# Step rows and diagonal selects for the causal mask, a second issuer for output weights, and a reordered second layer norm

## The edit

The mask matmul goes. Keys and queries get 31 more contraction rows (97 to 127), the first score matmul uses all 128: step row s has 1 in the queries below position 16 s and -2^100 in the keys from 16 s on, which masks all but the 16 x 16 blocks on the diagonal. GpSimd then sets the entries after the query in each diagonal 128 x 128 block of the exponentials to zero, for two heads at a time, and `sums` waits for it. The step rows of `qh` are copied again in each batch. ScalarE's queue issues the loads of `wo_g` and `wv_g` in place of SyncE's. The transpose of the last tile of the second layer norm, the latents, the norms and the latents' transposes are placed anew.

```diff
-DVE_AFTER = {0: 4, 1: 5}
+DVE_AFTER = {0: 5}
...
-FFN_NEXT = [("F", 0), ("F", 1), ("N", 0), ("T", 0), ("F", 2), ("N", 1), ("X", 0), ("F", 3), ("N", 2), ("Y", 0),
+FFN_NEXT = [("F", 0), ("F", 1), ("N", 0), ("F", 2), ("T", 0), ("N", 1), ("F", 3), ("X", 0), ("N", 2), ("Y", 0),
...
+    def stairs(pool, bb):
...
+        pool.tensor_copy(qh[QD:P, :, :], k_lo[QD:P, :].unsqueeze(1).broadcast_to((P - QD, HG, S))).then_inc(stair_done, 1)
+        pool.wait_ge(stair_done, bb + 1)
...
         @block.sync
...
-                    if first and g + 1 < G:
-                        sp.wait_ge(gw_used, ONE + g + 1)
-                        load_g(g + 1)
...
         @block.gpsimd
...
+            def past(b, g, p, kc):
+
+                u = b * G + g
+                pool.wait_ge(e_done, u * N_S + p * (N_S // 2) + S_END[kc] - N_S // 2)
+                alone(pool)
+                edge = p_of(kc, 2 * p, 2)[:, :, 0:P]
+                pool.affine_select(out=edge, in_=edge, compare_op=ALU.is_ge, fill=0.0, base=0,
+                                   pattern=[[0, 2], [1, P]], channel_multiplier=-1).then_inc(sel_done, 1)
+
             def batch(b, with_next, first):
                 for g in range(G):
+                    for kc in range(TC):
+                        past(b, g, 0, kc)
                     if g + 1 < G:
                         q_low(b, g + 1, 0)
+                    past(b, g, 1, 0)
                     if g + 2 < G:
-                        for which in range(2):
-                            q_sums(b, g + 2, which)
+                        q_sums(b, g + 2, 0)
+                    past(b, g, 1, 1)
+                    if g + 2 < G:
+                        q_sums(b, g + 2, 1)
+                    past(b, g, 1, 2)
+                    past(b, g, 1, 3)
                     if g + 1 < G:
                         q_low(b, g + 1, 1)
-                for t in range(3):
+                for t in range(TC if with_next else TC - 1):
                     low(pool, b, t)
+                if with_next:
+                    stairs(pool, b + 1)
+                    alone(pool)
...
         @block.scalar
...
+                            if g + 1 < G:
+                                load_g(g + 1)
...
                 for t in range(TC):
+                    if with_next and t == TC - 1:
+                        act.wait_ge(x2_done, ONE + (b + 1) * TC)
+                        act_latents(act, b + 1, 4)
...
         @block.tensor
...
-                pe.matmul(o, k_hi[0:QD + 1, k], qh[0:QD + 1, h0:h0 + nh, kc * P:], start=True, stop=False)
-                pe.matmul(ps_of(kc, nh, bank)[:, :, 0:P], mask[:, S - P:S],
-                          ident_b[:].unsqueeze(1).broadcast_to((P, nh, P)), start=False, stop=False)
+                pe.matmul(o, k_hi[:, k], qh[:, h0:h0 + nh, kc * P:], start=True, stop=False)
...
             def sums(b, g, kc):
                 u = b * G + g
-                pe.wait_ge(e_done, u * N_S + S_END[kc])
+                pe.wait_ge(sel_done, (2 * u + 1) * TC + kc + 1)
...
+                rows_t(2)
                 if with_next:
                     pe.wait_ge(x2_done, ONE + b * TC + 2)
                     pe_latents(pe, b + 1, 4)
-                rows_t(2)
+                    rows_t(3)
...
                 gate_up(0, 6, slice(0, S // 2))
-                rows_t(3)
                 if with_next:
                     pe.wait_ge(qa_done, b + 2)
+                else:
+                    rows_t(3)
...
         @block.vector
...
-                dve.wait_ge(h2lo_done, b * TC + 3)
-                low(dve, b, 3)
+                if with_next:
+                    pieces[4]()
+                else:
+                    dve.wait_ge(h2lo_done, b * TC + 3)
+                    low(dve, b, 3)
```

More of the change, by code:

```diff
@@ L29 @@
 NEG = -3.0e38
+BLOCK = S // 32
+N_STEP = S // BLOCK - 1
 EPS_LN, EPS_RMS, EPS_BIT = 1e-5, 1e-6, 1e-5
@@ L101, in adaln_block @@
     ones, _ = place("ones", (P, KVR))
-    ident_b, _ = place("ident_b", (P, P), BF16)
     mask, _ = place("mask", (P, S), BF16)
@@ L213, in adaln_block @@
     su_modall = sem("su_modall")
+    su_stair = sem("su_stair")
     waits_passed = sem("waits_passed")
@@ L255, in adaln_block @@
     e_done = sem("e_done")
+    sel_done = sem("sel_done")
+    stair_done = sem("stair_done")
     sum_done = sem("sum_done")
@@ L437, in ternary_up @@
         dve.scalar_tensor_tensor(w, raw, bit[:, 19:20], under, ALU.is_gt, ALU.subtract).then_inc(up_tern, 1)
+    def stairs(pool, bb):
+        if type(bb) is int and bb == 0:
+            pool.wait_ge(tra_done, KC)
+        else:
+            pool.wait_ge(trc_done, bb * TC)
+            alone(pool)
+            pool.wait_ge(h2lo_done, bb * TC)
+            alone(pool)
+        pool.tensor_copy(qh[QD:P, :, :], k_lo[QD:P, :].unsqueeze(1).broadcast_to((P - QD, HG, S))).then_inc(stair_done, 1)
+        pool.wait_ge(stair_done, bb + 1)
     with nc.Block() as block:
@@ L491, in _ @@
             pool.wait_ge(su_one, 1)
+            keys, steps = k_hi[QD:P, :].bitcast(F32), k_lo[QD:P, :].bitcast(F32)
+            pool.memset(keys, -2.0 ** 100).then_inc(su_stair, 1)
+            pool.memset(steps, 1.0).then_inc(su_stair, 1)
+            pool.wait_ge(su_stair, 2)
+            pool.affine_select(out=k_hi[QD:P, :], in_=keys, compare_op=ALU.is_ge, fill=0.0, base=0,
+                               pattern=[[1, S]], channel_multiplier=-BLOCK).then_inc(su_stair, 1)
+            pool.affine_select(out=k_lo[QD:P, :], in_=steps, compare_op=ALU.is_ge, fill=0.0, base=-1,
+                               pattern=[[-1, S]], channel_multiplier=BLOCK).then_inc(su_stair, 1)
+            pool.wait_ge(su_stair, 4)
+            pool.affine_select(out=k_hi[QD:P, :], in_=keys, compare_op=ALU.is_ge, fill=0.0, base=BLOCK - 1,
+                               pattern=[[-1, S]], channel_multiplier=BLOCK).then_inc(su_stair, 1)
+            pool.wait_ge(su_stair, 5)
             pool.memset(k_hi[QD:QD + 1, :].bitcast(F32), 1.0).then_inc(su_one, 1)
             pool.wait_ge(su_one, 2)
-            pool.tensor_copy(ident_b[:], ident[:]).then_inc(su_one, 1)
-            pool.wait_ge(su_one, 3)
+            stairs(pool, 0)
         @block.scalar
@@ L557, in _ @@
             pe.wait_ge(su_id, 5)
-            pe.wait_ge(su_one, 3)
+            pe.wait_ge(su_one, 2)
             pe_rows(pe, 0, 0, 4)
@@ L710, in _ @@
         def _(sp):
-            def load_g(g):
-                sp.dma_start(wo_g[:], wo[:, g * HG:(g + 1) * HG, :]).then_inc(gw_in, 16)
-                sp.dma_start(wv_g[:], wv[:, g * HG:(g + 1) * HG, :]).then_inc(gw_in, 16)
             def spread(g, row, slot):
@@ L733, in load_m @@
                 alone(sp)
+                if type(g) is int and g == 0 and p == 0:
+                    sp.wait_ge(stair_done, b + 1)
+                    alone(sp)
                 sp.dma_start(qh[QD:QD + 1, 2 * p:2 * p + 2, :].bitcast(F32),
@@ L772, in batch @@
                     sp.dma_start(gm_sb[:], mod_dram[b + 1, 2 * D:3 * D].partition_broadcast(P)).then_inc(ga_in, 16)
-            load_g(0)
             load_q(0, 0)
@@ L835, in _, with load_g @@
             act.preload_act_table_set("natural_log_exp_and_others")
+            def load_g(g):
+                act.dma_start(wo_g[:], wo[:, g * HG:(g + 1) * HG, :]).then_inc(gw_in, 16)
+                act.dma_start(wv_g[:], wv[:, g * HG:(g + 1) * HG, :]).then_inc(gw_in, 16)
             def copy_abs(b, g, bank):
@@ L907, in batch @@
                     act.activation(h2_hi[:, :, cols], h2[:, :, cols], ACT.Copy).then_inc(h2hi_done, 1)
-                if with_next:
-                    act.wait_ge(x2_done, ONE + (b + 1) * TC)
-                    act_latents(act, b + 1, 4)
                 for kind, ic, pair, n in ffn_order(with_next):
@@ L936, in piece @@
                         max_row(bb, 0, p, pair + p)
+            load_g(0)
             for kind, i, pair, n in paired(START):
@@ L975, in scores @@
                     pe.wait_ge(lo_done, u * 2 + p + 1)
+                if i == 0 and g == 0:
+                    pe.wait_ge(stair_done, b + 1)
                 if i >= 3 or g > 0:
@@ L1181, in batch @@
                     gate_up(ic, pair, slice(S // 2 if ic < 2 else 0, S))
+            pe.wait_ge(su_stair, 5)
             for kind, i, pair, n in paired(START):
```

## The program it belongs to

```python
mod = (silu(c) @ wmod).reshape(4, 6, 1, 512)            # sa, ca, ga, sb, cb, gb
h = layernorm(x) * (1 + ca) + sa
q = rmsnorm(h @ wq_a.T, q_ln) @ wq_b.T                  # 32 heads, 64 plain + 64 rotary
ckv, k_pe = split(h @ wkv_a.T, [32])
k_nope, v = split(rmsnorm(ckv, kv_ln) @ wkv_b.T)
scores = einsum("bqhd,bkhd->bhqk", q_full, k_full) * scale
scores = where(causal, scores, finfo.min)
x = x + ga * (softmax(scores) @ v) @ wo.T
h = layernorm(x) * (1 + cb) + sb
x = x + gb * bitlinear(bitlinear(h, w_gate) * bitlinear(h, w_up), w_down)
```

## Where the time went without the edit

| | us |
|---|---|
| median of 3 runs | 1213.63 |
| lowest, highest | 1212.01, 1220.0 |
| the profiled execution's own time | 1204.5 |
| its span | 1202.4 |
| PE busy | 1095.8 (91%) |
| DVE busy | 646.1 (54%) |
| ACT busy | 460.0 (38%) |
| POOL busy | 270.6 (23%) |
| 384 mask matmuls, L982, busy | 96.8 |

### Profiler output for the unedited kernel

The page is one execution under the profiler, slowest core; times in us unless marked ns, Lnnn a source line. Parts: engine busy times, 40 slices in busy tenths (PEclk is TensorE's granted clock), DMA queues, the critical chain, the costliest instruction groups (busy, mean ns, idle before and its releaser), DMA issues.

```text
span 1202.4 us, 18658 instructions
## 1 busy us (share of the span) xinstructions
PE 1095.8 (91%) x6278; PEld 696.1 (58%) x6278; DVE 646.1 (54%) x1924; ACT 460.0 (38%) x847; POOL 270.6 (23%) x169
## 2 busy tenths in 40 slices
PE   7737989989879999999879999999879999999897
PEld 1624545545657655565667656565667655564585
DVE  3734565664456466654544466654644566652622
ACT  0532444543322355452322345552322345452321
POOL 1012322420102334330102234330102334230101
PEclk9756899999989999999989999999989999999999
DMA  9831443440001232321001232331001333211000
GB/s 355 274 90 27 85 107 64 84 125 29 9 10 18 71 54 36 46 63 36 10 9 19 73 54 29 52 63 37 10 9 19 78 46 46 36 28 36 10 1 35
DMA packets 33017, 68.63 MB, mean 57 GB/s; under 512 B 4532, under 2 KB 7604, under 8 KB 31828
## 3 DMA queue, kind: packets, MB, share of 16 engines
q1 hardware_dynamic: 32920, 67.39, 24.8%
HBM read 37.71 MB, written 4.24 MB: 35 GB/s over the span
## 4 chain that ended last, share of the span: by engine, by line
PE 59%; DVE 4%; ACT 2%; issue 2%; DMA 1%; POOL 0%; DVEq 0%; POOLq 0%; ACTq 0%; SPq 0%
PE ps L1138 11%; PE ps L1046 7%; PE ps L984 6%; PE ps L981 5%; PE ps L950 5%; PE ps L959 5%; PE ps L985 5%; PE ps L1161 5%; PE ps L991 5%; PE ps L998 3%; PE ps L982 2%; DMA qh<-mrow_sb 1%; PE ps L333 1%; PE ps L966 1%; DVE inter L1308 1%
## 5 line engine op out<-in xcount | busy, mean ns | idle before, releaser
L1213 DVE CUSTOM_DVE_ANT_0 ps<-ps,mask 128x512 f32<-128x512 f32 (+3 forms) x512 | 241.1, 516 | 168.4 <-PE ps L959 164.6
L864 ACT ACTIVATE pts<-ps 128x512 f32<-128x512 f32 (+2 forms) x384 | 198.2, 526 | 240.6 <-PE ps L985 238.1
L799 POOL TENSOR_TENSOR ql<-raw,qh 96x1024 fp32r<-96x1024 f32 x64 | 152.4, 2384 | 389.8 <-ACT qh L851 389.8
L981 PE MATMUL ps<-qh,k_hi 97*128 97x512 f32 (+2 forms) x384 | 176.3, 459 | 16.0 <-DMA qh<-mrow_sb 13.7
L984 PE MATMUL ps<-qh,k_lo 96*128 96x512 f32 (+2 forms) x384 | 172.6, 450 | 0.0
L959 PE MATMUL ps<-k_hi,qh 96*128 96x512 f32 (+3 forms) x512 | 128.0, 336 | 12.4 <-ACT qh L851 10.4
L985 PE MATMUL ps<-ql,k_hi 96*128 96x512 f32 (+2 forms) x384 | 138.9, 362 | 0.0
L959 PEld LDWEIGHTS ps<-k_hi,qh 96*128 96x128 f32 x512 | 88.0, 192 | 55.8 <-DVE mt L1213 28.2
L1046 PE MATMUL ps<-g_sb,ut_sb 128*128 128x512 f32 x256 | 112.8, 594 | 2.6 <-DVE ut_sb L1231 2.6
L950 PE MATMUL ps<-qnT,wq_sb 128*128 128x512 f32 x192 | 104.9, 638 | 6.4 <-PEq L440 5.4
L981 PEld LDWEIGHTS ps<-qh,k_hi 97*128 97x128 f32 x384 | 74.1, 193 | 50.5 <-issue 18.2
(11 more groups left out here) (149 smaller groups left out, 1611.4 us busy)
## 6 DMA issues: line engine op xcount, KB each, us to landing
raw<-st SPq DMA_DIRECT2D x96, 256.0 KB, 5.5
wo_g<-wo SPq DMA_DIRECT2D x8, 1024.0 KB, 8.5
x_sb<-x SPq DMA_DIRECT2D x4, 1024.0 KB, 6.2
x_res<-x SPq DMA_DIRECT2D x4, 1024.0 KB, 5.1
out<-ut_sb SPq DMA_DIRECT2D x16, 256.0 KB, 2.1
gate_raw<-wg SPq DMA_DIRECT2D x1, 2752.0 KB, 23.6
up_raw<-wu SPq DMA_DIRECT2D x1, 2752.0 KB, 13.6
down_raw<-wd SPq DMA_DIRECT2D x1, 2560.0 KB, 17.5
```

Source lines behind the costliest of these rows:

```text
L799: pool.tensor_tensor(ql[0:QD, h, :], raw[g % 2][0:QD, h, :], qh[0:QD, h, :].bitcast(F32), ALU.subtract).then_inc(lo_done, 1)
L864: act.activation(p_of(kc, h0, nh), ps_of(kc, nh, i % 3), ACT.Exp, scale=SCALE).then_inc(e_done, 1)
L981: pe.matmul(o, k_hi[0:QD + 1, k], qh[0:QD + 1, h0:h0 + nh, kc * P:], start=True, stop=False)
L1213: dve.tensor_tensor_reduce(ps[:, bank, off:off + n], ps[:, bank, off:off + n], mask[:, S - n:S], 1.0, NEG, ALU.add, ALU.max, mt[:, h * TC ...
```

## Forecast, written ahead of the run

TensorE, busy 91% of the span, was taken to bound the kernel. 1214 - 50 (mask matmuls) - 25 (hand-over) - 3 (weights' issuer) + 10 (selects) gives 1146; clock recovery made it 1140 us, range 1110 to 1172.

## On the chip

Change in run time: -3.7%.

| | before | after |
|---|---|---|
| median, us | 1213.49 | 1169.89 |
| lowest, highest, us | 1212.01, 1220.0 | 1164.64, 1174.46 |
| ratio, with its 95% interval | 1 | 0.9629 [0.9573, 0.9685] |
| the profiled execution's own time, us | 1204.5 | 1174.46 |
| its span, us | 1202.4 | 1172.6 |

What follows compares the result with a forecast made beforehand.

Steps and rivals of the forecast that it cites:

- the mask part: Attention: 50 us saved by removing mask matmuls and 3 us by ScalarE issuing weights, against 10 us charged for selects.
- the hand-over: Attention to feed-forward: new order removes TensorE waits of 3.06 and 6.46 us; 29 us over three batches, 25 counted.
- 384 mask matmuls leave TensorE's queue: Attention scores: each unit falls from 0.83 to 0.70 us, saving 0.13 us a unit, 50 us in all.
- so what leaves its queue shortens the run: Whole kernel, above all attention: TensorE, busy 91% of the span, is the bound, so removed work saves time.
- a little more: TensorE clock, which falls after the hand-over waits: its recovery takes the forecast from 1146 to 1140 us.
- The copy of the steps hides behind the feed-forward: Feed-forward, once a batch: copying the step rows was to be hidden there, with no time charged.
- The selects, 0.4 us each and 10 us in all: GpSimd in attention: selects of 256 elements delay row-sum matmuls by 0.2 to 0.5 us a group.
- The rival, selects of 2 us that make GpSimd the bound: Attention: 8 slow selects make GpSimd 24 us a group against 20; kernel near 1330 us; chance of slower 0.03.
- 31 more contraction rows cost nothing: Score matmuls: added rows lengthen the contraction, not the columns, so no time was charged.
- Weights issued by ScalarE, 3 us in the first batch: Batch 0: issuing output weights from ScalarE may return some 3 us.

## Review

### Why the prediction was right in sum and wrong in its main step

Forecast were 1140 us, with a range of 1110 to 1172; the kernel took 1169.89, ratio 0.9629 [0.9573, 0.9685]. Direction and range held, at the range's edge, but the gain came from another part than the forecast said. That was partly luck: the mask part (50 for the matmuls and 3 for the other issuer, less 10 for the selects) gave 6 us in place of 43, and the hand-over 37 in place of 25, so that two errors set off part of each other.

The main cause: the reordered hand-over between attention and feed-forward made the gain. Alone, with the mask matmuls kept, it took the kernel to 1175.82 us, 37 of the 44 us. Of the 50 us counted for the mask matmuls only 14 came (putting them back into the changed kernel took it from 1169.89 to 1184.08 us), and some 8 of these, within the width of the intervals, went to the selects, the step rows and the other issuer. TensorE, freed of the matmuls, waited at every group boundary but the last of each batch for a small DMA, the 4 KB of negated row maxima.

- **384 mask matmuls leave TensorE's queue, 0.13 us a unit, so 50 us off the path.** This is the step that failed. The size was right where the matmuls stood: a unit fell from 0.83 to 0.69 us, and a group's stretch from its first score to the transpose of the next row maxima from 14.94 to 13.49 us. The failed part was "so what leaves its queue shortens the run". The next group's first score needs the row maximum by DMA. Before, that way was just covered by TensorE's other work, 4.2 us in most groups; after, it took 5.1 to 6.4 us. The waits on it rose from 13.7 to 41.8 us, and the clock fell to its lower level behind some of them: 0.97 and 0.98 were granted in the second and third batch's attention, 1.00 before. The three attention stretches of batches 1 to 3 went from 479.6 to 476.7 us together.
- **Why that way got longer.** The 4 KB row maximum follows three DMAs that spread 768 KB of queries for a later group. The spreads are released by GpSimd, halfway through the group, and came only 0.18 us earlier, while the transpose came 1.45 us earlier; so the small transfer's first record started 3.4 us after the transpose in place of 2.1, as the spreads ended. With the query sums, which release the spreads, put first in GpSimd's order, and nothing but that order altered, the spreads were gone in time, the way was 4.2 us again, and the kernel took 1119.57 us. With the mask matmuls kept and the selects left out, that same order gave 1161.13 us: so the mask part is worth 42 us once the row maximum has a free way, near the 43 forecast for it.
- **The hand-over, 25 us.** Right in mechanism, short in size: 37 us. The waits of 3.06 and 6.46 us a batch (7.56 in the first) vanished, and the clock, of which only "a little more" had been counted, rose in the second and third batch's feed-forward stretches from 0.95 and 0.97 to 0.99 and 1.00.
- **The copy of the steps hides behind the feed-forward.** Not wholly: beside the copy of 1.9 us a small VectorE operation took 1.82 us in place of 0.17, and the first down projection then waited 1.2 to 1.4 us a batch, where it waited under 0.5 in the kernel before and with the hand-over alone.
- **The selects, 0.4 us each and 10 us in all.** The duration held (407 ns), the place did not. They were charged at the row sums, which waited 6.5 us for them in the whole run. One stands on GpSimd's queue ahead of the sums that release the spreads: with the mask matmuls put back beside the selects the spreads started 0.4 us later against the group's first score than without selects. With the mask matmuls kept, the selects, the step rows and the other issuer together added 8.3 us (1175.82 to 1184.08), about the width of the intervals, where 10 less 3 had been counted; no run has the selects alone.
- **The rival, selects of 2 us that make GpSimd the bound,** did not come about: a select took 407 ns, and GpSimd was busy 382.6 us of 1172.6. Its load before was 6.6 us a group in the second batch (52.93 us in eight groups), a little under the 8 that the rival had put.
- **31 more contraction rows cost nothing:** held, 0.69 us a unit of 128 rows.
- **Weights issued by ScalarE, 3 us in the first batch:** not tried alone; it stays open. The first batch's attention took 190.0 us before and 189.7 after.

Would another queue have helped? Issued from ScalarE's queue, the row maximum started 3.3 us after the transpose as well, and the kernel took 1177.55 us. The Trainium skill, in "Trainium Kernel Development and Optimization", section "Key Constraints", says that DMAs from the Sync, Scalar and GpSimd queues run on the same 16 DMA engines. By that rule the move could not take the spreads out of the way, and the trace agrees: 3.33 us against 3.38. The Trainium skill's page "DMA: Bandwidth & Descriptors", section "Queues, rings and completion order", adds that each DMA engine takes turns between queues but drains a whole packet before it switches. The traces can be read that way, as the small transfer started only when the spreads were ending, on either queue; they do not show the packets' bounds.

### What to carry to other kernels

An engine that is busy in 99% of a stretch may still stand beside a second chain of almost the same length. Before work is taken off it, list the transfers that it only just does not wait for (here the row maximum, covered by 4.2 us of other work), and ask what each one's start hangs on and whether that moves along with the rest. When a small, urgent DMA shares the engines with a bulk one, release the bulk one earlier; moving the small one to another queue bought nothing here.

### What the runs showed of the hardware that was not expected

- A 4 KB DMA had its first record 1.3 to 1.4 us after its issue where the 768 KB of spreads ended 0.4 or 1.7 us after that issue, and 2.6 us after it where they ended 3.0 us after it, whether issued from the same queue (3.38 us after the transpose) or from another (3.33).
- A matmul of 128 columns between wide ones was listed as 0.23 us busy, but removing it brought the following ones forward by 0.14 us (0.83 to 0.69 us a unit).
- A wait of 1.29 us at a group boundary was followed by a stretch at the lower clock (0.52 granted from 458.40 to 461.50), while the wait of 1.30 us ahead of 704.91 was not.
- A VectorE operation on 8 columns took 1.82 us beside a GpSimd copy of 1.9 us, and 0.17 us in the kernel that has no such copy.
